# Distance keys from 64-row operands with squares, and a new order of the first and last steps, in a nearest-neighbour graph convolution

### What is the reference?

```python
emb = jnp.einsum('bnc,ec->bne', x_flat, dist_w)
sq = jnp.sum(emb * emb, axis=-1)
d2 = sq[:, :, None] + sq[:, None, :] - 2.0 * jnp.einsum('bne,bme->bnm', emb, emb)
dist = jnp.sqrt(jnp.clip(d2, 0.0))
_, idx = jax.lax.top_k(-dist, K)                      # K = 24
adj = knn_mask & (dist <= THRESHOLD)                  # THRESHOLD = 10
adj_f = (adj | jnp.eye(N, dtype=bool)[None]).astype(x.dtype)
X_lin = x_flat @ fc_w.T + fc_b
Dv = jnp.clip(jnp.sum(adj_f, axis=2), EPS, None)
De = jnp.clip(jnp.sum(adj_f, axis=1), EPS, None)
S = (adj_f / De[:, None, :]) @ adj_f.transpose(0, 2, 1) / Dv[:, :, None]
out_flat = S @ X_lin + x_flat
o = batch_norm(out_flat) * bn_gamma + bn_beta
return o * jax.nn.sigmoid(o)
```

### What was edited?

It does these things together:

- Four copies of the embedding fill all 128 rows; the right operand of a key holds 32 rows of the embedding and 32 of its squares for each half, and the left operand 32 rows of embedding and 32 of the constant -0.5. The products of summed squares (norms on TensorE) and the single-row norms go. The column norm enters the key by the product with the squares; the row norm is the bias of the key's copy.
- Row norms, one per partition, come from eight products of right with a constant column per image, into the key banks (a pair of its own in the rotation for images 1 to 3), and ScalarE copies them; the way through HBM goes.
- The first image's operands are shared out anew between VectorE and ScalarE; its features are filled and copied in step 0 instead of ahead of the fourth key, and their pieces are made in steps 0 and 1. The embedding of image 1 is made in step 1 instead of 0.
- Candidates of the first tile go ahead of the group inverse of image 1.
- In each step the mark follows the adjacency, ahead of the key's copy.
- At the end the last flag goes ahead of the scatter of tile 29, and the second half of image 2's product goes behind the split of the last scaled sums.

```diff
-EMB_STEPS = {0: 1, 5: 2, 10: 3}
+EMB_STEPS = {1: 1, 5: 2, 10: 3}
...
+X_STEPS = {0: [(0, 0), (0, 1)], 3: [(1, 0)], 4: [(1, 1)], 8: [(2, 0)], 9: [(2, 1)], 18: [(3, 0), (3, 1)]}
...
+        c[row:row + E, C_LR] = 1.0
+        c[row + E:row + 2 * E, C_LR + 1] = -0.5
+        c[row + E:row + 2 * E, C_LR + 2 + row // SECOND] = -0.5
...
+            if b * TILES + t - 2 in EMB_STEPS:
+                got.append(("norm", EMB_STEPS[b * TILES + t - 2], 0))
...
-            def norms(b):
-                pe.wait_ge(s["e_sq"], b + 1)
...
+            def row_norms(b):
+                pe.wait_ge(s["r_made"], rights(b))
+                if b > 0:
+                    for h in range(2):
+                        bank_free(pair["norm", b, 0], h)
+                for t in range(TILES):
+                    half = C_LR + 2 + t // TH
+                    mm = pe.matmul(norms_at(b)[:, t:t + 1], right[:, b % 2, t % TH * P:(t % TH + 1) * P],
+                                   cst[:, half:half + 1], start=True, stop=True, skip_group_check=True)
...
             embed(0)
-            norms(0)
+            row_norms(0)
             group_means(1, 1, 2)
             keep_busy(3)
             fill_key(0, 0)
             group_variances(1, 1, 2)
             fill_key(0, 1)
             fill_key(0, 2)
+            fill_key(0, 3)
             for h in range(2):
                 fill_x(0, h)
-            fill_key(0, 3)
...
+                    if k - 2 in EMB_STEPS:
+                        row_norms(EMB_STEPS[k - 2])
...
+            flag(ALL - 1)
             scatter(ALL - 3)
-            flag(ALL - 1)
             scatter(ALL - 2)
...
+            def squares(b):
+                for row in (E, SECOND + E):
+                    act.activation(right[row:row + E, b % 2, :], po[row:row + E, 0, :], ACT.Square).then_inc(s["r_made"], 1)
+            def make_right(b):
...
+                act.activation(right[:, b % 2, :], po[:, 0, :], ACT.Copy).then_inc(s["r_made"], 1)
+                act.wait_ge(s["r_made"], rights(b) - 2)
+                squares(b)
...
-                    act.activation(key[:, k % KEYS, cols], pg[:, h, :], ACT.Copy).then_inc(s["drained"], 1)
+                    act.activation(key[:, k % KEYS, cols], pg[:, h, :], ACT.Identity, bias=nsq[:, b, t:t + 1])\
+                        .then_inc(s["drained"], 1)
...
-            for h in range(2):
-                drain_x(0, h)
             drain_key(0, 3)
...
                         adjacency(k - 1)
+                        mark(k - 1)
                     if k - 2 in EMB_STEPS:
                         operands(EMB_STEPS[k - 2], 1)
...
                         drain_key((k + AHEAD) // TILES, (k + AHEAD) % TILES)
-                    if k > 0:
-                        mark(k - 1)
+                    if k - 2 in EMB_STEPS:
+                        copy_norms(EMB_STEPS[k - 2])
                     if k in EMB_STEPS:
-                        squares(EMB_STEPS[k])
+                        make_right(EMB_STEPS[k])
...
-            dve.wait_ge(s["n_filled"], 1)
-            dve.tensor_scalar(right[:, 0, :], po[:, 0, :], cst[:, C_LR + 2:C_LR + 3], cst[:, C_LR + 3:C_LR + 4],
-                              ALU.mult, ALU.add).then_inc(s["r_made"], 1)
+            dve.wait_ge(s["po_filled"], 1)
+            for row in (0, SECOND):
+                dve.tensor_copy(right[row:row + E, 0, :], po[row:row + E, 0, :]).then_inc(s["r_made"], 1)
+            dve.wait_ge(s["po_filled"], 2)
+            dve.tensor_scalar(left[:, 0, HALF:N], po[:, 1, :], cst[:, C_LR:C_LR + 1], cst[:, C_LR + 1:C_LR + 2],
+                              ALU.mult, ALU.add).then_inc(s["l_made"], 1)
             group_scale(1, 1, 2)
             dve.wait_ge(s["x_in23"], 16)
             group_stats(2, 3)
+            candidates(0, range(CHUNKS))
             group_inverse(1, 1, 2)
-            candidates(0, range(CHUNKS))
...
-            for h in range(2):
-                out_part(B - 2, h)
+            out_part(B - 2, 0)
             scale_t(B - 1)
             split_last_t(B - 1)
+            out_part(B - 2, 1)
```

More of the change, by code:

```diff
@@ L36 @@
 SCALE_STEP = 3
-EMB_STEPS = {0: 1, 5: 2, 10: 3}
-X_MIDDLE = {1: (0, 1), 4: (1, 0), 5: (1, 1), 10: (2, 0), 12: (2, 1), 20: (3, 0), 21: (3, 1)}
-X_LOW = {2: (0, 1), 4: (1, 0), 5: (1, 1), 11: (2, 0), 13: (2, 1), 20: (3, 0), 21: (3, 1)}
+EMB_STEPS = {1: 1, 5: 2, 10: 3}
+X_MIDDLE = {0: (0, 0), 1: (0, 1), 4: (1, 0), 5: (1, 1), 10: (2, 0), 12: (2, 1), 20: (3, 0), 21: (3, 1)}
+X_LOW = {0: (0, 0), 1: (0, 1), 4: (1, 0), 5: (1, 1), 11: (2, 0), 13: (2, 1), 20: (3, 0), 21: (3, 1)}
 WIDEN_STEPS = {6: (0, 1), 7: (2, 3), 8: (4, 5), 10: (6,), 11: (7,)}
-X_STEPS = {3: [(1, 0)], 4: [(1, 1)], 8: [(2, 0)], 9: [(2, 1)], 18: [(3, 0), (3, 1)]}
+X_STEPS = {0: [(0, 0), (0, 1)], 3: [(1, 0)], 4: [(1, 1)], 8: [(2, 0)], 9: [(2, 1)], 18: [(3, 0), (3, 1)]}
 T_BLOCKS = HALF // (C + 1)
 T_BANKS = -(-TILES // T_BLOCKS)
-ROWS = E + 2
 SECOND = P // 2
@@ L70 @@
 HIGHEST = -1.0e-20
-C_GROUP, C_IDENT, C_SQ, C_LR = 0, P, 2 * P, 3 * P
-C_ONE = C_LR + 4
-C_END = C_ONE + 1
+C_GROUP, C_IDENT, C_LR = 0, P, 2 * P
+C_END = C_LR + 4
 def constants():
@@ L80, in constants @@
     c[:, C_IDENT:C_IDENT + P] = np.eye(P)
-    c[:, C_ONE] = 1.0
     for row in (0, SECOND):
[L84 to L89, removed]
+        c[row:row + E, C_LR] = 1.0
+        c[row + E:row + 2 * E, C_LR + 1] = -0.5
+        c[row + E:row + 2 * E, C_LR + 2 + row // SECOND] = -0.5
     return c
@@ L94, in halves, with build @@
     return [(h, slice(h * HALF, (h + 1) * HALF)) for h in range(2)]
-def build(nc, x, fc_wT, fc_b, dist_wide, gamma, beta, const, norm_rows, inv_rows, out):
+def build(nc, x, fc_wT, fc_b, dist_wide, gamma, beta, const, inv_rows, out):
     ctx = ExitStack()
@@ L128, in build @@
         filler = sb("filler", [P, HALF], BF16)
-        esq = sb("esq", [P, HALF])
         left = sb("left", [P, 2, N])
@@ L171, in build @@
         names = ("const_in d_in w_in x_in0 x_in1 x_in23 out_done setup ones_cols gstat gmean gdm gvar gsd gscale "
-                 "xn0_ready xn_ready filled drained po_filled po_drained e_sq n_filled l_made r_made norm_out "
+                 "xn0_ready xn_ready filled drained po_filled po_drained l_made r_made norms_summed norms_made "
                  "x_hi x_res x_mid "
@@ L177, in build @@
         s = {n: sem("s_" + n) for n in names}
-        norm_in = [sem(f"s_norm_in{b}") for b in range(B)]
         ht_in = [sem(f"s_ht_in{t}") for t in range(TILES)]
@@ L195, in least_at, with norms_at, rights @@
             return least[row:row + 1, 0:1]
+        def norms_at(b):
+            return (pg[:, 0, :] if b > 0 else pt[:, 2, :])[:, 0:TILES]
+        def rights(b):
+            return 4 + 3 * b
         g_sums = [misc, misc, pt[:, 0, :]]
@@ L279, in _ @@
             sp.dma_start(x_sb[:, 2:B, :], x[2:B].rearrange("b c n -> c b n")).then_inc(s["x_in23"], 16)
[L281 to L289, removed]
             def inverse_out(b):
@@ L307, in transpose @@
                 sp.dma_start_transpose(HT[:, t, :, :], H[:, k % HS, :]).then_inc(ht_in[t], 16)
[L309 to L312, removed]
             for b in range(B):
@@ L317, in _ @@
                         inverse_in(b - 1)
[L319 to L323, removed]
                     if t == TILES - 1 and b < B - 1:
@@ L335, in _ @@
             group = cst[:, C_GROUP:C_GROUP + P]
-            sqsum = cst[:, C_SQ:C_SQ + P]
             def group_means(k, a, z):
@@ L368, in embed @@
                     mm.then_inc(s["po_filled"], 1)
-            def norms(b):
-                pe.wait_ge(s["e_sq"], b + 1)
-                for h in range(2):
[L374 to L379, removed]
+            def row_norms(b):
[7 more added lines that the diff above has]
+                                   cst[:, half:half + 1], start=True, stop=True, skip_group_check=True)
+                    if b > 0 and t < 2:
+                        mm.then_inc(s["filled"], 1)
+                mm.then_inc(s["norms_summed"], 1)
             def fill_x(b, h):
@@ L396, in fill_key @@
                 if t == 0:
-                    pe.wait_ge(s["r_made"], b + 1)
+                    pe.wait_ge(s["r_made"], rights(b))
                     pe.wait_ge(s["l_made"], 2 * b + 2)
@@ L510, in _ @@
                         embed(EMB_STEPS[k])
-                    if k - 1 in EMB_STEPS:
-                        norms(EMB_STEPS[k - 1])
                     for bb, h in X_STEPS.get(k, []):
-                        fill_x(bb, h)
+                        if bb > 0:
+                            fill_x(bb, h)
                     if k == 1:
@@ L543, in group_sd @@
                 act.activation(gn_sd[:, a:z], g_sums[k][:, B:B + z - a], ACT.Sqrt, bias=eps_col[:, :]).then_inc(s["gsd"], 1)
-            def squares(b):
-                act.wait_ge(s["po_filled"], 2 * po_pair["emb", b] + 1)
-                act.activation(esq[:, :], po[:, 0, :], ACT.Square).then_inc(s["e_sq"], 1)
             def copy_left(b, h):
```

(49 more changed lines are left out.)

### What does the profiler show before the change?

One profiled execution on the slowest core, in us unless ns is written; L12 is line 12 of the kernel. 1 busy time (PEld: TensorE's weight loads), 2 busy tenths in 40 slices (PEclk: granted clock), 3 DMA queues, 4 the chain that ended last, 5 costly groups with the idle time before them and its releaser, 6 DMA issues.

```text
span 190.5 us, 4121 instructions
## 1 busy us (share of the span) xinstructions
PE 157.4 (83%) x1262; PEld 102.2 (54%) x1264; DVE 150.3 (79%) x891; ACT 113.2 (59%) x217; POOL 79.0 (41%) x96
## 2 busy tenths in 40 slices
PE   7888798599968999699999699999944999979200
PEld 2323432167436664367769266765724888969100
DVE  1766999496887949995999996869989983399873
ACT  2146978688787968855594973555862543053091
POOL 1004294026954372646224677644214338480100
PEclk9999999789999999999999859999997899999855
DMA  6901000172734932481733547354509583620047
GB/s 180 297 34 1 2 3 1 5 110 45 68 58 56 74 42 55 137 121 26 115 65 47 39 95 121 82 31 85 110 1 60 128 147 60 125 42 3 0 152 292
DMA packets 44411, 14.84 MB, mean 78 GB/s; under 512 B 41816, under 2 KB 42456, under 8 KB 44384
## 3 DMA queue, kind: packets, MB, share of 16 engines
q1 hardware_dynamic: 43520, 14.14, 41.8%
q10 hardware_dynamic: 864, 0.40, 0.8%
HBM read 4.02 MB, written 2.13 MB: 32 GB/s over the span
## 4 chain that ended last, share of the span: by engine, by line
PE 51%; ACT 15%; DVE 13%; issue 9%; DMA 4%; POOL 4%; ACTq 1%; DVEq 1%; POOLq 0%; SPq 0%
PE pt L429 15%; PE pg L403 13%; PE po L454 11%; DVE cand L837 5%; DMA HT<-H 4%; PE po L366 4%; PE pt L475 4%; ACT key L601 3%; ACT H L610 3%; ACT left L551 3%; PE po L390 2%; POOL wide L727 2%; DVE xn L1038 2%; POOL xn L736 1%; DVE cwork L855 1%
## 5 line engine op out<-in xcount | busy, mean ns | idle before, releaser
L837 DVE MAX8 cand<-key 128x8 f32<-128x64 f32 x512 | 81.0, 210 | 0.4
L429 PEld LDWEIGHTS pt<-xp,H 128*128 128x128 bf16 x768 | 46.6, 100 | 20.4 <-issue 15.7
L429 PE MATMUL pt<-xp,H 128*128 128x128 bf16 (+1 forms) x768 | 51.4, 226 | 3.5 <-DVE t L931 3.5
L601 ACT ACTIVATE key<-pg 128x512 f32<-128x512 f32 x64 | 34.6, 591 | 27.5 <-PE pg L403 27.1
L727 POOL CAST wide<-HT 128x1024 fp32r<-128x1024 bf16 x31 | 31.7, 1040 | 39.7 <-DMA HT<-H 28.4
L403 PE MATMUL pg<-right,left 64*128 64x512 f32 x128 | 40.5, 672 | 2.5 <-ACT key L601 1.7
L610 ACT ACTIVATE H<-key,bound 128x1024 bf16<-128x1024 f32 x32 | 36.6, 1144 | 8.6 <-DVE bound L873 8.1
L454 PE MATMUL po<-wide,tp 128*128 128x512 f32 x96 | 26.0, 415 | 1.6 <-ACT tp L629 1.6
L454 PEld LDWEIGHTS po<-wide,tp 128*128 128x128 f32 x96 | 18.1, 198 | 5.2 <-ACTq L567 1.7
L879 DVE COPY least<-misc 1x1 f32<-1x1 f32 x19 | 2.9, 153 | 19.4 <-PE misc L411 19.1
L705 POOL TENSOR_TENSOR xr<-x,xp 128x512 f32<-128x512 f32 x8 | 9.0, 1128 | 18.6 <-ACT xp L591 18.6
(11 more groups left out here) (94 smaller groups left out, 193.5 us busy)
## 6 DMA issues: line engine op xcount, KB each, us to landing
out<-xn SPq DMA_DIRECT2D x7, 256.0 KB, 2.2
dvb<-inv_rows SPq DMA_DIRECT2D x3, 512.0 KB, 4.3
x_sb<-x SPq DMA_DIRECT2D x1, 1024.0 KB, 6.0
x_sb<-x SPq DMA_DIRECT2D x1, 512.0 KB, 3.5
HT<-H SPq DMA_TRANSPOSE x32, 3.6
x_sb<-x ACTq DMA_DIRECT2D x1, 256.0 KB, 3.2
x_sb<-x SPq DMA_DIRECT2D x1, 256.0 KB, 3.6
out<-xn SPq DMA_DIRECT2D x2, 128.0 KB, 2.5
```

Of the source, the lines that this page charges most:

```text
L429: mm = pe.matmul(pt[:, j // T_BLOCKS, at:at + wide], lhs, x_cols(b, t, q, wide), start=(t == 0 and j % T_BLOCKS == 0 and q == 0), stop=(t ...
L601: act.activation(key[:, k % KEYS, cols], pg[:, h, :], ACT.Copy).then_inc(s["drained"], 1)
L837: ins = dve.max(cand[:, k % 2, c, :], key[:, k % KEYS, c * CHUNK:(c + 1) * CHUNK])
```

### How fast was the old version?

| what | value |
|---|---|
| time, median of 3 runs | 192.29 us (190.72 to 192.70) |
| the profiled execution's own time | 192.38 us |
| its span in the trace | 190.5 us |
| busy: PE, DVE, ACT, POOL | 157.4, 150.3, 113.2, 79.0 us |
| mean granted TensorE clock | 0.935 |
| chain that ended last, share of the span | PE 51%, ACT 15%, DVE 13%, issue 9% |
| key copies (ACT, L601) | 64 of 591 ns |
| marks (ACT, L621) | 32 of 296 ns |

### What happened to the run time?

Change in run time: +15.0%.

The kernel became slower: 222.9 us (median of 10 runs, 218.7 to 226.7) against 192.8 us (median of 10, 189.9 to 195.7). The ratio is 1.150 with a 95% interval of 1.138 to 1.162. The profiled execution took 219.3 us, with a span of 217.5 us; before it was 192.4 and 190.5. The mean granted TensorE clock fell from 0.935 to 0.867. Some executions of each kernel run at a lower granted clock than the rest and take some per cent longer; every ratio in this document leaves them out, so it can differ from the quotient of two medians, and where one time is taken from another the text says which times they are.

What follows compares the result with a forecast made beforehand. A chain through all engines until the first search, then steps shared by VectorE, ScalarE and TensorE with two flag waits. Head -1.5, marks -4.5, norms +4, tail -0.2: about -2.2 us, 190.1 us, likely 185.5 to 195.0.

Steps and rivals of the forecast that it cites:

- the term for the norms in the middle of the kernel: Middle, three images: norms 1.9 us of TensorE instead of 1.09, about 1 us stop, ScalarE 0.8 us more; +4 us in all.
- The prediction's own other side: Middle: the norms' stop for a free bank pair delays scatters by 2 us and more per image; 195.0 us, slower 0.25.
- Marks ahead of the key's copies: Middle: a mark ahead of a key's two copies saves 0.5 us at each of some 9 further TensorE stops; -4.5 us.
- The prediction's own rival: Middle: the marks' gain only moves into waits for keys, beside delayed scatters; 195.0 us, slower by over 1% 0.25.
- The head: Up to the first search with a flag: its mark comes earlier since copying the features left the stretch ahead; -1.5 us.
- The tail: End: 0.65 of 1.29 us ahead of scaling moves behind the split, mostly paid later; earlier last flag frees nothing; -0.2 us.

### Why was the prediction wrong?

The prediction was 190.1 us, 185.5 to 195.0; measured were 222.9 us.

**The main cause** is the row-norm products of images 1 to 3 at their new place. With them left out, and a scaled copy of the first image's norms instead, the profiled execution took 196.2 us instead of 219.3, and before the change 192.4: 23 of the 27 us hang on them (by the medians, 201.9, 222.9 and 192.8 us, 21 of 30). They share the two banks through which the keys go, so TensorE must first wait until ScalarE has copied the key it has just filled: 2.5, 3.4 and 3.5 us in the three steps. The products then run at a granted clock of 0.50 and take 3.5 us instead of 1.95; for image 2 the clock falls from 1.00 in the stop itself, for images 1 and 3 it was low before. ScalarE stands 3.7 us waiting for them, and the scatter (images 2 and 3) and the flag, for which VectorE waits, come behind it all. The flags of those three steps fell back by 6.6, 6.8 and 8.9 us. With the stop kept and one product instead of eight the profiled execution took 209.7 us; so the stop carries some 13.5 us and the other seven products 9.6. With all eight set behind the flag it took 210.7 us: the place gave back 8.6 us, and the products, short waits ahead of them and half the clock behind them cost the rest in the step that follows.

**The step that failed** was the term for the norms in the middle of the kernel. The prediction saw the wait for the key pair and put it at about 1 us; with 0.8 us more of TensorE's time for the products and 0.8 us for ScalarE it made it 4 us for three images. The three steps measured 22.3 us. The term did not add up either: its parts are 2.6 us for an image and 7.8 for three, and it does not say what would hide the rest. Three things were priced wrong. One microsecond is about the length of ScalarE's two copies (1.1 us), as if it took up the key at once; but in its program order an adjacency, a mark and a copy of the left operand (in the last case also the copies of the scaled sums) stand ahead. The products were priced at full clock and ran at half. And that the flag comes behind them, so that VectorE and ScalarE stand as well, was not counted: VectorE's idle time ahead of flag reads rose from 19.1 to 44.3 us. The prediction's own other side, scatters delayed by "2 us and more" in each of three images, was this mechanism; with 7.4 us for an image its price was more than three times too small.

**Marks ahead of the key's copies, -4.5 us:** nothing came, and the premise was misread. The prediction took 0.5 us for some 9 of 13 stops, 22.5 us in all, in which TensorE waits for marks. The view behind these numbers adds the idle time of TensorE's weight loads and of its matmuls, which the profile lists as two engines, so one stop can stand in it twice. TensorE's matmuls alone waited 8.7 us for marks, in 5 stops. These are the two groups of matmuls, the flag's and the key's, before and after (behind the last bar: idle time ahead, and what ended most of it):

```profile
L411 PE MATMUL misc<-one_b,marks 128*1 128x1 bf16 x32 | 5.1, 164 | 8.9 <-ACT marks L621 8.7
L403 PE MATMUL pg<-right,left 64*128 64x512 f32 x128 | 40.5, 672 | 2.5 <-ACT key L601 1.7
...
L393 PE MATMUL misc<-one_b,marks 128*1 128x1 bf16 x32 | 5.1, 164 | 7.7 <-ACT marks L619 7.7
L385 PE MATMUL pg<-right,left 64*128 64x512 f32 x128 | 46.8, 711 | 2.6 <-ACT key L598 2.5
```

TensorE waited 1.0 us less for marks and 0.8 us more for key copies. With the weight loads counted in it is the same picture: 22.5 us for marks and 5.3 for keys before, 18.8 and 8.8 us after.

The prediction's own rival, that the gain only moves into waits for keys, is what happened.

**The head, -1.5 us:** the operands came nearly as foreseen (first key filled from 14.48 us, foreseen 14.9; candidates from 16.36, foreseen 16.1), but the first flag that VectorE waits for came at 35.46 us in both kernels. The feature copies that left the stretch ahead of it stand in step 0 now, ahead of the same adjacency, and the making of image 1's right operand stands ahead of the next. So 0.0 us came.

**The tail, -0.2 us:** held in kind. The scaling begins 0.04 us behind the last scatter instead of 0.73, and from that scatter to the end it is 24.0 us instead of 23.8. So nothing was gained. In all, the spans differ by 27.0 us: 0.0 up to the first flag that VectorE waits for, 22.3 in the three steps with row norms, 4.5 in the others up to the last of them, 0.2 behind it.

**Two costs were missing.** A bias column makes the key's copy 681 ns instead of 591; the kernel before with just that took 1.013 of its time, about 2.5 us (0.5 to 4.5). The Trainium skill, "ScalarE: Activation LUTs", section "What ACT_TABLE_LOAD costs", puts a per-partition pointer operand at about 93 ns; the trace agrees, with 90 ns for the key's one and 180 ns for the two of the left operand's copy (771 ns). The other is the right operand's buffer: the copy for image 3 in step 10 must wait for the last key of image 1, which TensorE fills in step 11. ScalarE stood 3.3 us there, ahead of an adjacency and its mark. With the products left out and a third buffer for the operands this stop shrank to 1.25 us, and the time was 1.007 of the kernel before (0.999 to 1.015). So the products, this wait and the bias account for the loss within the spread of the runs; how the last few microseconds divide between bias and buffer stays open.

### What carries over to other kernels?

A small product put into a bank that another engine must first empty costs the time until that engine gets to it in its program order, and everything that stands behind it in the queue; so look at what the other engine has ahead of that copy, not at the copy's own length. Look also at what waits behind it: set behind the flag, the products still cost 14.5 us more than left out (210.7 against 196.2); a place where the banks are free anyway was not tried here. Moving one of two waits of the same engine on the same partner earned nothing here, as the other grew by about as much: add both up before counting the gain. And where a view sums idle time over an engine's weight loads and its matmuls, take the matmuls alone before pricing a stop.

### What did the hardware show?

TensorE's clock fell here right behind a stretch in which the profile counts the engine as busy. With the one-column products set behind the flag, for image 3, TensorE was busy from a gather into 1.95 us of these products at a granted clock of 1.00, and behind them, after 0.3 us of waiting, the clock was 0.50 (1.2 GHz) for a key of 2.08 us. With 64 columns instead of one in the same place the clock stayed at 1.00 and the key behind took 1.13 us. This is one look of each, and the cause is not settled by it. The Trainium skill, "TensorE: Matmul & The Clock Gate", section "What's actually happening", says that the clock is set by how busy TensorE's array has been recently; here the profile's busy time alone did not foretell it. The one-column products cost no less for being narrow: 16 passes took 1.95 us at one column and 2.00 us at 64.
